# Operand rows padded to 64 with zeros, and constant rows issued later, in five attention phases

### Which function is being tuned?

```python
def _attn(q, k, v):
    scale = 1.0 / math.sqrt(HEAD_DIM)
    scores = jnp.einsum('bqhd,bkhd->bhqk', q, k) * scale
    w = jax.nn.softmax(scores, axis=-1)
    out = jnp.einsum('bhqk,bkhd->bqhd', w, v)
    B, Lq = (out.shape[0], out.shape[1])
    return out.reshape(B, Lq, D_MODEL)
```

### What was edited?

The two ones rows of `kst` (maximum rows of `qst`) move from rows 49 and 50 of each half to rows 62 and 63. The maxima matmul then spans 62 rows and the scores matmul 64. GpSimd sets both tiles to zero at the start of the projections. The constant rows are issued after the fourth store instead of ahead of the first, behind a wait for the zeros.

```diff
-MAX_ROW = MASK_ROW + 1
-KROWS = MAX_ROW + PARTS
+KROWS = HALF_ROWS
+MAX_ROW = KROWS - PARTS
+NCROWS = 1 + PARTS
...
+CONST_AFTER = 3
...
-        for dst, src in ((kst[low + MASK_ROW:low + MAX_ROW, :, :, 0:nk].rearrange("r g i n -> r (g i) n"), mask[0:1, 0:nk]),
-                         (qst[low + MASK_ROW:low + MAX_ROW, :, :, :].rearrange("r u i n -> r (u i) n"),
-                          m.const_rows[1:2, 0:CH]),
-                         (kst[low + MAX_ROW:low + KROWS, :, :, 0:nk].rearrange("r g i n -> r (g i) n"),
-                          m.const_rows[1:KROWS - MASK_ROW, 0:nk])):
-            rows, n = src.shape
-            sp.dma_start(dst.bitcast(F32), src.unsqueeze(1).broadcast_to([rows, dst.shape[1], n])).then_inc(signal.sem, 16)
+        one = m.const_rows[1:2, :]
+        for dst, src in ((kst[low + MASK_ROW:low + MASK_ROW + 1, :, :, 0:nk], mask[0:1, 0:nk]),
+                         (kst[low + MAX_ROW:low + KROWS, :, :, 0:nk], one[:, 0:nk]),
+                         (qst[low + MASK_ROW:low + MASK_ROW + 1, :, :, :], one[:, 0:CH])):
+            flat = dst.rearrange("r g i n -> r (g i) n")
+            sp.dma_start(flat.bitcast(F32), src.unsqueeze(1).broadcast_to(flat.shape)).then_inc(signal.sem, 16)
...
         def _(sp):
-            if stored:
-                kst, qst, nk, masked = operands
-                load_constant_rows(nc, m, sp, kst, qst, nk, masked, m.sig["constants"])
             for f in split:
                 n = feature_jobs[f][2]
                 sp.wait_ge(s_sp.sem, s_sp.at(f + 1))
                 sp.dma_start(feature_jobs[f][4], parts[:, f % R, :, 0:n].bitcast(F32)).then_inc(s_slot[f % R].sem, 16)
+                if f == CONST_AFTER:
+                    kst, qst, nk, masked = operands
+                    sp.wait_ge(s_zero.sem, s_zero.at(2))
+                    load_constant_rows(nc, m, sp, kst, qst, nk, masked, m.sig["constants"])
...
+        @block.gpsimd
+        def _(pool):
+            if stored:
+                for stack in operands[0:2]:
+                    nc.gpsimd.memset(stack[:, :, :, :].rearrange("p g i n -> p (g i n)").bitcast(F32), 0.0).then_inc(s_zero.sem, 1)
...
                             act.wait_ge(s_slot[r].sem, s_slot[r].at(16 * len(range(r, NK + 1, R))))
+                        act.wait_ge(s_zero.sem, s_zero.at(2))
                         load_queries(m, act, qst, 0, m.sig["q_in0"])
                         load_keys(m, act, kst, 0, nk, m.sig["k_in0"])
```

More of the change, by code:

```diff
@@ L130, in setup_phase @@
         plus_one += [m.col["l1"], m.col["l1"] + 4, m.col["l3"] + 2, m.col["l3"] + 8]
-        NSTORE = 1 + KROWS - MASK_ROW
+        NSTORE = 1 + NCROWS
         loads = [(lnw[:, i], d["l0_ln_wT"][i].rearrange("(k p) n -> p k n", p=P)) for i in range(3)]
@@ L153, in _ @@
             sp.wait_ge(s_const.sem, s_const.at(2))
-            for r in range(KROWS - MASK_ROW):
+            for r in range(NCROWS):
                 sp.dma_start(m.const_rows[r:r + 1, :], const[:, min(r, 1), :].bitcast(F32)).then_inc(s_out.sem, 16)
@@ L465, in projection_phase @@
     s_slot = [m.sig[f"stored{i}"] for i in range(4)]
+    s_zero = m.sig["zeros_set"]
     NF, NJ = len(feature_jobs), len(feature_jobs) + len(token_jobs)
@@ L624, in projection_phase @@
     if stored:
+        s_zero.advance(2)
         for s in (s_p1, s_sp):
@@ L1694 @@
 normalised a_turned a_saved y_ready x_added w_folded x_biased up_ready gelu_ready r_ready r_logits r_max
-r_shifted r_exp r_sum r_recip r_probs gate_ready gate_biased gate_open y_summed y_taken router_in stage_a stage_b ctx_back
+r_shifted r_exp r_sum r_recip r_probs gate_ready gate_biased gate_open y_summed y_taken router_in stage_a stage_b ctx_back zeros_set
 hid_high hid_low down_done h_high h_low w1_high w1_low w2_high w2_low""".split()
@@ L1731, in build @@
         m.mask_row = dram("mask_row", (1, NS2), F32)
-        m.const_rows = dram("const_rows", (KROWS - MASK_ROW, T), F32)
+        m.const_rows = dram("const_rows", (NCROWS, T), F32)
         hT = m.attn[:, 0:KD * T].rearrange("p (k t) -> p k t", k=KD)
```

### Where does the old version spend its time?

How to read it: one execution, slowest core, us unless ns; L and a number is a source line. 1 busy time by engine, 2 the same in 40 slices (tenths; PEclk the granted TensorE clock), 3 DMA queues, 4 the chain that set the end, 5 groups by cost and what they waited for, 6 DMA issues and landing times. The chain is left out here.

```text
span 4790.0 us, 61907 instructions
## 1 busy us (share of the span) xinstructions
PE 4383.2 (92%) x24152; PEld 2138.9 (45%) x24152; DVE 3458.6 (72%) x6168; ACT 2669.2 (56%) x3084; POOL 172.4 (4%) x180
## 2 busy tenths in 40 slices
PE   5899999889999897999988989879999997999998
PEld 3333333444444473444444478733333343444447
DVE  5699999568988655888852224558999954888864
ACT  2277777517777631777751224316777761677764
POOL 0000000000000011000010000010000011000002
PEclk9599999969999995999998989959999996999999
DMA  6400000150000005000000010160000006000001
GB/s 172 78 12 12 8 12 8 33 112 12 12 15 12 22 25 103 12 15 12 12 11 29 0 36 1 37 110 8 12 12 9 11 19 126 10 13 12 15 5 37
DMA packets 80678, 144.89 MB, mean 30 GB/s; under 512 B 16721, under 2 KB 34706, under 8 KB 77983
## 3 DMA queue, kind: packets, MB, share of 16 engines
q1 hardware_dynamic: 72084, 121.49, 10.0%
q10 hardware_dynamic: 8302, 19.44, 2.6%
HBM read 96.61 MB, written 44.27 MB: 29 GB/s over the span
## 5 line engine op out<-in xcount | busy, mean ns | idle before, releaser
L856 DVE TENSOR_REDUCE at_mpart<-at_mxp 128x1 f32<-128x512 f32 x4352 | 2716.0, 683 | 355.3 <-PE at_mxp L739 355.1
L828 ACT ACTIVATE at_probs<-at_scores 128x1024 f32<-128x1024 f32 (+1 forms) x2272 | 2197.9, 1021 | 810.5 <-PE at_scores L753 802.9
L739 PE MATMUL at_mxp<-kst,qst 49*128 49x512 f32 x4352 | 1782.6, 473 | 158.3 <-PEq L468 87.9
L739 PEld LDWEIGHTS at_mxp<-kst,qst 49*128 49x128 f32 x4352 | 750.8, 195 | 1481.5 <-DVE at_mpart L856 1250.1
L764 PE MATMUL at_acc<-at_probs,at_vst 128*32 128x512 f32 (+1 forms) x9088 | 1222.3, 610 | 2.8 <-ACT at_probs L828 2.5
L753 PE MATMUL at_scores<-qst,kst 51*128 51x512 f32 (+1 forms) x4544 | 1121.0, 431 | 14.3 <-ACT at_probs L828 14.3
L753 PEld LDWEIGHTS at_scores<-qst,kst 51*128 51x128 f32 (+1 forms) x4544 | 546.2, 186 | 172.0 <-ACT at_probs L828 111.1
L764 PEld LDWEIGHTS at_acc<-at_probs,at_vst 128*32 128x32 f32 (+1 forms) x9088 | 179.4, 108 | 275.9 <-issue 262.9
L997 DVE RECIPROCAL op_rd<-op_po 128x16 f32<-128x16 f32 x80 | 18.7, 234 | 195.6 <-PE op_po L950 195.3
L820 ACT COPY at_vst<-at_scores 128x256 f32<-128x256 f32 (+1 forms) x71 | 26.4, 372 | 230.2 <-PE at_scores L772 230.2
L510 PE MATMUL pj_ps<-attn,w 128*128 128x512 f32 x256 | 125.0, 632 | 27.3 <-DVE attn L541 22.8
(11 more groups left out here) (216 smaller groups left out, 3570.7 us busy)
## 6 DMA issues: line engine op xcount, KB each, us to landing
qst<-q_parts SPq DMA_DIRECT2D x450, 64.0 KB, 2.3
q_parts<-pj_parts SPq DMA_DIRECT2D x40, 512.0 KB, 3.6
k_parts<-pj_parts SPq DMA_DIRECT2D x34, 512.0 KB, 10.3
kst<-k_parts ACTq DMA_DIRECT2D x36, 200.1 KB, 12.5
kst<-k_parts SPq DMA_DIRECT2D x36, 200.1 KB, 11.6
kst<-k_parts ACTq DMA_DIRECT2D x24, 256.0 KB, 15.7
kst<-k_parts SPq DMA_DIRECT2D x24, 256.0 KB, 14.8
qst<-m_scratch SPq DMA_DIRECT2D x160, 8.0 KB
```

The lines of the kernel that those rows point to most:

```text
L739: last = pe.matmul(mxp[:, n % 3, 0:width], qst[rows, u % QRING, i, qt * P:(qt + 1) * P], kst[rows, g, i, key:key + width], start=True, sto ...
L828: nc.scalar.activation(probs[0:r, G % 2, 2 * half:2 * half + 2, :], scores[0:r, 2 * half:2 * half + 2, :], ACT.Exp, scale=1.0 / DH ** 0.5) ...
L856: nc.vector.reduce_max(mpart[:, u % 2, e, i * QT + qt, part:part + 1], mxp[:, n % 3, 0:whole[part][1]], AX).then_inc(s_mt.sem, 1)
```

### How long did it take before?

| what | value |
|---|---|
| time, median of 3 | 4797.61 us (4793.4 to 4798.31) |
| profiled execution: time, span | 4791.8 us, 4790.0 us |
| TensorE busy (matmul) | 4383.2 us, 92% |
| VectorE busy | 3458.6 us, 72% |
| ScalarE busy | 2669.2 us, 56% |
| GpSimd busy | 172.4 us, 4% |
| maxima matmul, 49 x 512, 4352 times | 1782.6 us, mean 473 ns |
| scores matmul, 51 x 512, 4544 times | 1121.0 us, mean 431 ns |
| reduction of the maxima, 4352 times | 2716.0 us, mean 683 ns |
| mean granted TensorE clock | 0.93 |

### What happened to the run time?

Faster: a run takes 0.9% less time than it did.

The changed kernel takes 4745.32 us (median of 7 runs, 4740.37 to 4770.12) against 4793.40 us for the kernel before (7 runs beside it). The ratio is 0.991, with a 95% interval of 0.9894 to 0.9926: faster by 48 us. The profiled execution of after took 4757.9 us, with a span of 4756.1 us against 4790.0 us, so its trace shows 34 us of difference and not 48.

The account below looks back on a forecast made before the run. The prediction took slow TensorE to bound the V steps, VectorE's reductions and the full clock the steady part. With no clock gain and 15 us lost in projections, 4797.6 + 15 = 4812 us, range 4735 to 4830.

Parts of the forecast that it names:

- The clock limits the V steps, VectorE would otherwise: Starts of the five attention phases: TensorE at 0.50 paces each 3.15 us step; VectorE's reductions take only 1.89 us.
- 13 more rows, all zeros, change little of that: V steps: already holding matmuls of 128 rows without a clock rise, they would stay at 0.50 with 62-row maxima.
- The gain if the clock rose: about 55 us: V steps, 71 in all: at most 71 x 1.26 = 89 us saved, some 55 us after the rise's delay.
- The projections lose 3 us per phase, 15 us in all: Projections: zeros and six constant transfers, about 0.6 us of issue each, ahead of the fifth store cost this time.
- In the last projections the fifth store would wait for zeros until about 3980.3: Last attention's projections: zeros begun near 3966.6 end near 3980.3, then six transfers precede the fifth store, formerly issued at 3981.43.
- In the steady part: Steady part of attention: VectorE's reductions and the full clock already set the pace; more rows cost no columns.
- 4743 us, if the clock rose after all: V steps: the row count itself lifts the clock, ending at about 4743 us; chance of a faster kernel 0.33.

### Why was the prediction wrong?

I forecast 4812 us, 15 us slower than before; the kernel took 4745.32 us, 48 us faster. The main cause is TensorE's clock at the start of the five attention phases, in the V steps, where three maxima matmuls alternate with one tile of V. With maxima of 62 rows the clock rose there from 0.50 to 1.00; with 49 rows in the otherwise identical kernel it stayed at 0.50, and the kernel took 4821.23 us instead of 4745.32. That is 76 us gained. The rest of the change takes 29 us of it back (4821.23 against 4792.11 us before), which leaves the 48 us measured, within the intervals.

- *The clock limits the V steps, VectorE would otherwise.* Right. A step of three maxima and one tile of V took 3.15 us at 0.50, with VectorE busy for 1.89. At 1.00 it took 1.98 us, with VectorE busy for 1.84.
- *"13 more rows, all zeros, change little of that."* This is the step that failed: the clock was forecast to stay at 0.50 with 62 rows. I argued that the step already held matmuls of 128 rows and the clock had not risen for them, so rows could hardly matter. The runs showed the opposite, and sharply: 49 and 56 rows left the clock at 0.50 through the whole of the V steps (50.8 us in the first phase), 62 rows brought it to a mean of 0.88 in the same steps (34.8 us), and it rose in the other four phases too. That the rows hold only zeros did not prevent it. The trace of before could not have told how many rows suffice; it showed only that 49 did not. What it did show was a TensorE busy without a pause at half clock, so being busy had not been enough there, and the row count was what the change altered in that loop. I gave a faster kernel a third of the chances, which was too little for an effect on which the trace was silent.
- *The gain if the clock rose: about 55 us, which was only an estimate.* Too low. The profiled execution shows 65 us in the starts (317 to 252), the medians 76. In that execution the clock rose sooner in some phases than in others: starts with 13 steps took 51.0, 44.8 and 49.6 us. Had all three taken 44.8, the saving would be 2 x 16.4 + 3 x 14.3 = 76 us, the figure of the medians; that the other runs rose that soon was not seen, since they have no trace. Their mean clocks fit it: 0.948 to 0.951 in the five faster runs, 0.947 in the profiled one, 0.944 in the slowest.
- *The projections lose 3 us per phase, 15 us in all.* The direction was right, the term mis-sized: moving the transfers alone cost 26 us, and the traces show 5 to 12 us per phase, 42 us in all, in the changed kernel. I charged the transfers with their issue, about 0.6 us each. Their cost is in moving: they write one or two partitions each and trickled for some 10 us after their issue, and the stores of queries queued behind them landed after 11.9 us (median of three) instead of 3.8. Their old place was good: in the first projections they trickled to an end at about 80 us, when the first store came.
- *In the last projections the fifth store would wait for zeros until about 3980.3, 13.6 us after they begin.* Right in kind: there the transfers were issued 0.03 us after the zeros ended, 13.4 us after they began. The wait has a price: in the three projections where the queue waited, the kernels with zeros took 198.6 to 198.7 us in all (49 or 62 rows of maxima alike), and the kernel before with the transfers moved and no zeros 189.1. The times hide it, 4821.23 us with zeros and 49-row maxima against 4817.88 without zeros, because the kernel with zeros also has scores over 64 rows and is 9 us faster behind the starts.
- *In the steady part, where maxima, scores and weighing are interleaved, VectorE's reductions and the full clock already set the pace.* Nearly right, but a small term was put at nothing. The clock was not always full: in the trace of before it fell back to 0.50 for six short stretches, and the part took 3074.2 us in the five phases. With scores over 64 rows it never fell back, and the part took 3062.9 to 3063.8 us in three traces, whether the maxima had 49, 56 or 62 rows. With scores over 51 rows and the transfers moved it fell back six times and took 3071.7. That points to the rows of the scores; no run changed them alone.
- *4743 us, if the clock rose after all.* The time fits the measured 4745 us only because two errors nearly cancel: I left the rest of the change out of it (29 us net) and set the gain too low (by 21 us).

The Trainium skill, "TensorE: Matmul & The Clock Gate", section "Part 1: The HAM clock gate", says that the default state is throttled and that activity releases the throttle, by how busy TensorE has been recently. The rise from 0.50 to 1.00 agrees. But busy time alone did not decide it here: TensorE was busy for 10.00 of 10.00 us at 0.50 before, and the clock rose when the maxima spanned 62 rows, 13 of them zeros. The Trainium skill, "TensorE: Matmul & The Clock Gate", section "LDWEIGHTS (loading the stationary operand)", says that a weight load's time goes by its columns and not by the rows of the contraction. The trace agrees: the loads for the maxima took 182, 183 and 335 ns (shortest, median, longest) with 49 rows and 182, 183 and 336 ns with 62, so the added rows did not lengthen the loads. A V step at 0.50 took 3.15 us with either count.

### What carries over to other kernels?

Where TensorE is busy without a pause and its granted clock is still at half, and the engine behind it has slack, it is worth trying to fill the contraction up with zero rows; here 13 rows of zeros were worth 76 us, 7 rows nothing. Whether this holds in another loop has to be measured there. Put slow transfers to one or two partitions where their queue is idle, as here the wait for a store issued behind them became a wait for them: the same six transfers cost 26 us more over five phases behind the fourth store than in front of the first. A version that keeps the rows and has the zeros written early enough for the constant rows to go first again might win back both the place and the wait; this was not tried.

### What was not expected of the hardware?

The clock rose with rows that hold zeros in both operands: 62 rows, 49 of them with data, raised it, while 49 and 56 left it at 0.50 for 51 us of dense work in the first phase. The clock fell back from 1.00 to 0.50 where the maxima ran alone at VectorE's pace, with 62 rows too. Later in the phase, with TensorE dense, short falls to 0.50 stand only in the traces with scores over 51 rows, six in each of two, and not in the three with 64. And six broadcast transfers to one or two rows each, about 0.4 MB in the first projections (2 x (128 + 64 + 12) KB), needed about 10 us after their last issue with nothing beside them, while stores of 512 KB over all partitions moved at 385 GB/s.
